# Pair products with the weights stationary, selector sums, and a fourth group of tables looked up by one-hot

**Profiler page.** The page is one execution under the profiler, slowest core; times in us unless marked ns, Lnnn a source line. Parts: engine busy times, 40 slices in busy tenths (PEclk is TensorE's granted clock), DMA queues, the critical chain, the costliest instruction groups (busy, mean ns, idle before and its releaser), DMA issues.

```text
span 159.9 us, 2385 instructions; the slowest of 8 cores (151.7 to 159.9 us)
## 1 busy us (share of the span) xinstructions
PE 142.8 (89%) x874; PEld 100.1 (63%) x874; DVE 92.3 (58%) x111; ACT 35.7 (22%) x202; POOL 53.3 (33%) x60
## 2 busy tenths in 40 slices
PE   2995969897999991799999999999897899999994
PEld 2763646663667660567667857878563276688993
DVE  1534490969886983073669967473541677559010
ACT  3000120122011000102128531211187310380021
POOL 0504224724453422446353744473544000000000
PEclk9999985589569999557999999999999689999999
DMA  2955432230332794000000001000100000000000
GB/s 30 208 171 175 142 124 29 70 90 12 90 90 36 195 312 90 28 12 8 8 12 10 8 8 16 4 14 10 13 6 12 2 4 0 0 0 4 0 0 0
DMA packets 6373, 8.18 MB, mean 51 GB/s; under 512 B 2361, under 2 KB 3911, under 8 KB 6362
## 3 DMA queue, kind: packets, MB, share of 16 engines
q1 hardware_dynamic: 4278, 7.04, 15.7%
q0 software_dynamic: 1792, 0.92, 4.1%
q10 hardware_dynamic: 292, 0.07, 0.2%
HBM read 8.03 MB, written 0.00 MB: 50 GB/s over the span
## 4 chain that ended last, share of the span: by engine, by line
PE 53%; DMA 32%; issue 6%; POOL 3%; ACT 3%; another core or an unknown queue 2%; DVE 1%; SPq 0%; POOLq 0%
DMA emb<-in_tbl,idx 29%; PE t_ps L931 20%; PE sum_ps L853 16%; PE side_ps L964 5%; PE t_ps L863 4%; PE side_ps L915 3%; POOL emb L649 3%; DMA idx<-in_ids 2%; PE side_ps L968 1%; PE t_ps L1017 1%; PE t_ps L901 1%; ACT prod_d L690 1%; ACT x_t L666 1%; DVE prod_blk L829 1%
## 5 line engine op out<-in xcount | busy, mean ns | idle before, releaser
L649 POOL DMA_INDIRECT emb<-in_tbl,idx x56 | 53.1, 947 | 68.6 <-DMA emb<-in_tbl,idx 56.2
L829 DVE TENSOR_TENSOR prod_blk<-t_ps,emb_e 128x768 f32<-128x768 f32 (+10 forms) x64 | 49.9, 819 | 30.7 <-PE t_ps L931 28.5
L931 PE MATMUL t_ps<-w,x_t 32*128 32x384 f32 (+12 forms) x304 | 50.2, 532 | 2.4 <-DVE prod_blk L829 1.9
L853 PE MATMUL sum_ps<-ident,prod_blk 128*128 128x128 f32 x320 | 44.7, 293 | 0.0
L853 PEld LDWEIGHTS sum_ps<-ident,prod_blk 128*128 128x128 f32 x320 | 38.4, 151 | 10.0 <-issue 8.7
L931 PEld LDWEIGHTS t_ps<-w,x_t 32*128 32x128 f32 x304 | 21.9, 206 | 17.1 <-issue 13.0
L901 PE MATMUL t_ps<-look,hot 125*128 125x256 f32 x48 | 19.0, 563 | 3.2 <-DMA look<-in_tbl_look 1.9
L901 PEld LDWEIGHTS t_ps<-look,hot 125*128 125x128 f32 x48 | 13.1, 287 | 8.0 <-DMA look<-in_tbl_look 3.3
L673 ACT COPY emb_e<-emb 128x128 f32<-128x128 f32 (+1 forms) x22 | 8.4, 420 | 37.8 <-DVE emb L796 23.1
L829 DVE TENSOR_TENSOR prod_d<-t_ps,emb 128x640 f32<-128x640 f32 (+2 forms) x12 | 11.0, 931 | 6.7 <-PE t_ps L931 4.3
L690 ACT ACTIVATE prod_d<-prod_d 128x32 f32<-128x32 f32 x66 | 14.1, 218 | 2.7 <-DVE prod_d L829 1.9
(11 more groups left out here) (37 smaller groups left out, 40.0 us busy)
## 6 DMA issues: line engine op xcount, KB each, us to landing
w<-in_w_quads SPq DMA_DIRECT2D x10, 320.0 KB, 10.2
look<-in_tbl_look SPq DMA_DIRECT2D x3, 500.0 KB
w<-in_w SPq DMA_DIRECT2D x5, 256.0 KB
emb<-in_tbl,idx POOLq DMA_INDIRECT x56
w<-in_W_top SPq DMA_DIRECT2D x1, 512.0 KB
w<-in_w SPq DMA_DIRECT2D x1, 212.0 KB
w<-in_w SPq DMA_DIRECT2D x1, 100.0 KB
ident<-in_ident ACTq DMA_DIRECT2D x1, 64.0 KB, 1.9
```

What stands on the lines that cost most here:

```text
L649: pool.indirect_dma_start(out=emb[t][:, f * E:(f + 1) * E], out_offset=None, in_=tables[f], in_offset=bass.IndirectOffsetOnAxis(ap=idx[t][ ...
L829: dve.tensor_tensor(dst, tv, xj, ALU.mult).then_inc(prod_done, 1)
L853: m = pe.matmul(sum_ps[0:n, k % SUMS, :], blk_view(k)[:, e, 0:n], ident[:, :], start=(e == 0), stop=(e == E - 1), is_transpose=True)
L931: m = pe.matmul(t_ps[:, plan.slot["step", g], x * BANK:x * BANK + cols], x_t[row:row + E, t, i // QUADS, :], w[row:row + E, a:a + cols], s ...
```

**Timings so far.**

- Time, median of 3: 161.94 us (160.56 to 164.3)
- Profiled execution, its own time: 161.67 us
- Its span, slowest of 8 cores: 159.9 us (the others 151.7 to 157.0)
- PE matmuls busy: 142.8 us, 89%, x874
- PE weight loads busy: 100.1 us, 63%
- VectorE busy: 92.3 us, 58%, x111
- ScalarE busy: 35.7 us, 22%, x202
- GpSimd busy: 53.3 us, 33%, x60
- Share of the chain that ended last: PE 53%, DMA 32% (gathers 29%)

**Reference program.**

```python
def reference(dense_ctx, ids, tbl_0, ..., tbl_39, W_top1, b_top1, W_top2, b_top2, W_top3, L0_rec_bilinear_matrices):
    e = jnp.stack([tbl_0[ids[:, 0]], ..., tbl_39[ids[:, 39]]], axis=1)        # (2048, 40, 32)
    iidx, jidx = jnp.triu_indices(40, k=1)
    z = jnp.einsum('bpd,pde,bpe->bp', e[:, iidx, :], L0_rec_bilinear_matrices, e[:, jidx, :])   # (2048, 780)
    h = jnp.concatenate([z, dense_ctx], axis=1)
    h = jnp.maximum(h @ W_top1 + b_top1, 0.0)      # 796 -> 512
    h = jnp.maximum(h @ W_top2 + b_top2, 0.0)      # 512 -> 256
    return h @ W_top3                              # 256 -> 1
```

**Patch.** Both tiles are now done together, 256 samples wide. The bilinear matrices are stationary (32 rows of one field x 128 columns, the matrices of four partner fields), the turned vectors of that field move. A step covers one field and one or two blocks of four partners; VectorE multiplies with `x_t` itself, and a selector (`pick`, 128 x 32) adds the 32 elements of each of the four pairs by a product into 32 rows of PSUM, in one of four column quarters. Sixteen tables are looked up by one-hot (four of 1,250 rows are new), with the table rows stationary, in column quarters, accumulated over 8 or 10 parts; no mask and no fold are left. 48 gathers remain, the two tiles in turn. The order of the work is written out by hand.

```diff
+QUAD = P // E
+NQ = NF // QUAD
+TRING = 5
+HRING = 8
+PRING = 12
+SMALL = (((4, 9, 10, 14), 8), ((16, 23, 27, 32), 8), ((33, 35, 38, 39), 8), ((1, 5, 7, 12), 10))
+HALVES = (NQ - 1,)
...
+    PE = ("cast*2 look*8 step*1 cast*1 step*2 look*8 sum*1 step*2 cast*1 step*2 look*8 sum*6 step*4 look*8",
+          "step*2 look*2 sum*2 step*5 sum*4 step*3 tr*1 sum*4 step*5 sum*5 step*4 tr*1 sum*4 step*2 tr*1 step*7",
+          "sum*3 step*4 sum*8 step*4 h1*1 step*4 sum*12 step*4 h1*1 tr*1 step*4 sum*4 step*5 sum*4 step*4 sum*6",
+          "step*3 sum*4 step*4 tr*1 sum*4 step*5 sum*3 step*4 h1*1 tr*2 h1*1 step*4 sum*7 step*5 sum*8 step*9",
+          "sum*5 step*5 sum*3 step*4 sum*8 step*4 sum*10 h1*3")
+    DVE = ("hot*12 mult*2 hot*5 mult*1 hot*4 mult*3 hot*2 mult*1 hot*7 mult*1 hot*2 mult*1 hot*2 mult*106",)
+    ACT = ("ids*2 stack*1 ids*1 stack*1 ids*1 stack*5 zsave*1 stack*2 zsave*1 stack*2 zsave*2",)
...
+        t_ps = psum("t_ps", [P, TRING, BANK])
+        z_ps = psum("z_ps", [P, BANK])
+        h1_ps = psum("h1_ps", [P, 2, BANK])
...
+            load_w(LQ)
+            for q in range(LQ + 1, NQ):
+                wait_row(sp, (q - LQ - 1) * QUAD * TILES + 2)
+                load_w(q)
...
             for k in range(TILES * NFG):
+                f, t = divmod(k, TILES)
+                ahead = 1 if k % 4 == 0 else LANES
                 for old in range(max(k - LANES, 0), k - ahead + 1):
                     wait_row(pool, old)
                 pool.indirect_dma_start(
...
+                if what == "hot":
+                    q, c = n
+                    k = NLOOK[q, c]
+                    if c == 0:
+                        dve.wait_ge(ids_spread, q + 1)
+                    if k >= HRING:
+                        dve.wait_ge(look_made, k - HRING + 1)
+                    dve.tensor_scalar(hot[0:LROWS, k % HRING, :], ids_all[0:LROWS, q, :],
+                                      ramp[0:LROWS, RAMP[EACH[q]] + c:RAMP[EACH[q]] + c + 1],
                                       None, ALU.is_equal).then_inc(hot_done, 1)
                 else:
+                    k, = n
+                    s = steps[k]
+                    wait_stack(dve, s.q, plan.part_of(s.q, QUAD - 1 if s.q in s.bs else s.r))
+                    dve.wait_ge(t_ready, k + 1)
+                    if k >= PRING:
+                        dve.wait_ge(summed, k - PRING + 1)
+                    dve.tensor_tensor(prod[:, k % PRING, 0:s.n * B], t_ps[:, plan.slot["step", k], 0:s.n * B],
+                                      x_t[:, s.bs[0]:s.bs[0] + s.n, :].rearrange("p q b -> p (q b)"),
+                                      ALU.mult).then_inc(prod_done, 1)
...
                 elif what == "look":
...
+                    for x in range(QUAD):
+                        i = pe.matmul(t_ps[x * E:(x + 1) * E, plan.slot["look", q, c], 0:B],
+                                      look[q][0:LROWS, x, c * E:(c + 1) * E],
+                                      hot[0:LROWS, k % HRING, x * B:(x + 1) * B], start=c == 0, stop=c == EACH[q] - 1)
+                    i.then_inc(look_made, 1)
                 elif what == "tr":
+                    q, part = n
+                    hi = 2 if q in HALVES and part == 0 else QUAD
+                    k = plan.gathers_to(q, hi)
+                    for x in range(k - LANES, k):
+                        wait_row(pe, x)
...
                 elif what == "step":
+                    k, = n
+                    s = steps[k]
+                    pe.wait_ge(w_in[s.q], 16)
+                    wait_stack(pe, s.q, plan.part_of(s.q, s.r))
+                    wait_banks(("step", k))
+                    a = s.r * E
+                    for x, col in enumerate(s.cols):
+                        i = pe.matmul(t_ps[:, plan.slot["step", k], x * B:(x + 1) * B],
+                                      w[a:a + E, col:col + P], x_t[a:a + E, s.q, :], start=True, stop=True)
+                    i.then_inc(t_ready, 1)
                 elif what == "sum":
+                    k, = n
+                    s = steps[k]
+                    pe.wait_ge(prod_done, k + 1)
...
+                    for x, (slot, half) in enumerate(s.z):
+                        g, j = slot % QUAD, slot // QUAD % (SLOTS // QUAD) * QUAD
+                        key = slot // SLOTS, g
+                        lo, n = (0, 2 * B) if half is None else (half * B, B)
+                        i = pe.matmul(z_ps[g * E:(g + 1) * E, lo:lo + n], pick[:, E - QUAD - j:2 * E - QUAD - j],
+                                      prod[:, k % PRING, x * B:x * B + n],
+                                      start=plan.z_first[key] == (k, x), stop=plan.z_last[key] == (k, x))
+                    i.then_inc(summed, 1)
```

More of the change, by code:

```diff
@@ L16 @@
 from contextlib import ExitStack
-from itertools import zip_longest
 import numpy as np
@@ L57 @@
+NL = LQ * QUAD
 NFG = NF - NL
[L58 to L102, removed]
@@ L105 @@
-class Plan:
[L111 to L148, removed]
+FIELDS = [f for fields, _ in SMALL for f in fields]
@@ new lines, with __init__ @@
+FIELDS += [f for f in range(NF) if f not in FIELDS]
+EACH = [each for _, each in SMALL]
+KINDS = sorted(set(EACH))
+LOOKS = [(q, c) for q in range(LQ) for c in range(EACH[q])]
+NLOOK = {what: k for k, what in enumerate(LOOKS)}
+RAMP = {each: sum(x for x in KINDS if x < each) for each in KINDS}
+HALVES = (NQ - 1,)
+SLOTS = 32
+FILLS = 3
+class Step:
+    def __init__(self, q, r, bs):
+        self.q, self.r, self.bs = q, r, bs
+        self.n = len(bs)
+        self.cols = [(q * (q + 1) // 2 + b) * P for b in bs]
+        self.z = []
@@ L165, in __init__ @@
[L165 to L258, removed]
@@ L260, in __init__ @@
-        counts = {"zt": self.kz, "h1": self.kc, "h2": M1 * M2, "y": M2}
-        self.mlp_count = [counts[what] for what, _ in MLP]
+        for q in range(NQ):
+            rows = [(0, 1), (2, 3)] if q in HALVES else [tuple(range(QUAD))]
+            for part in rows:
+                rounds = -(-(q + 1) // 2)
+                for p in range(rounds):
+                    for r in part:
+                        last = q if r < QUAD - 1 else q - 1
+                        bs = [b for b in (2 * p, 2 * p + 1) if b <= last]
+                        if bs:
+                            steps.append(Step(q, r, bs))
+            if q in HALVES:
+                mine = [s for s in steps if s.q == q]
+                late = [s for s in mine if q in s.bs and s.r < 2]
+                steps = [s for s in steps if s.q != q] + [s for s in mine if s not in late] + late
@@ new lines, in __init__ @@
+        self.steps = steps
+        self.ns = len(steps)
+        slot, half = 0, None
+        for s in steps:
+            if half is not None and half // SLOTS != slot // SLOTS:
+                half = None
+            if slot < SLOTS * FILLS and s.n == 2:
+                s.z = [(slot, None)]
+                slot += 1
+            elif s.n == 1 and half is not None:
+                s.z = [(half, 1)]
+                half = None
+            elif s.n == 1 and slot < SLOTS * FILLS:
+                s.z = [(slot, 0)]
+                half = slot
+                slot += 1
+            else:
+                for _ in s.bs:
+                    s.z.append((slot, 0))
+                    slot += 1
@@ new lines, in __init__ @@
+        self.chunks = 2 * FILLS + 1
+        assert slot - SLOTS * FILLS <= SLOTS
+        self.fills = FILLS + 1
+        self.fill_of = lambda n: n // SLOTS
+        self.fill_last = [max(k for k, s in enumerate(steps) if any(n // SLOTS == f for n, _ in s.z))
+                          for f in range(self.fills)]
+        first, last = {}, {}
+        for k, s in enumerate(steps):
+            for x, (n, _) in enumerate(s.z):
+                key = n // SLOTS, n % QUAD
+                first.setdefault(key, (k, x))
+                last[key] = (k, x)
@@ new lines, in __init__ @@
+        self.z_first, self.z_last = first, last
+        self.rows = [[None] * P for _ in range(self.chunks)]
+        for s in steps:
+            for x, b in enumerate(s.bs):
+                n, h = s.z[0] if len(s.z) == 1 else s.z[x]
+                half = x if h is None else h
+                c = 2 * (n // SLOTS) + half
+                row = n % QUAD * E + n // QUAD % (SLOTS // QUAD) * QUAD
+                for j in range(QUAD):
+                    i, o = s.q * QUAD + s.r, b * QUAD + j
+                    if b < s.q or j > s.r:
+                        assert self.rows[c][row + j] is None
+                        self.rows[c][row + j] = (i, o)
@@ L262, in __init__, with part_of, gathers_to @@
+        every = [(min(p), max(p)) for c in self.rows for p in c if p]
+        assert sorted(every) == [(i, j) for i in range(NF) for j in range(i + 1, NF)]
+        self.parts = []
+        for q in range(LQ, NQ):
+            self.parts += [(q, 0, 2), (q, 2, 4)] if q in HALVES else [(q, 0, 4)]
         self.plan_orders()
+    def part_of(self, q, r):
```

(261 more changed lines are left out.)

583 lines of the change are left out of this document (96 added, 487 removed).

**Effect.** New time over old: 1.037, so slower.

The changed kernel takes 167.43 us (median of 4 runs, 165.6 to 168.83), against 161.58 us before: 1.037 times the time, 95% interval 1.020 to 1.053. It is slower. The profiled execution took 167.61 us and its slowest core has a span of 165.8 us. This ratio and every time of the experiments further down come from undisturbed runs, in which neither die was held at a lower clock than the other.

The account below looks back on a forecast made before the run. PE (104 us overlapped plus about 30 us, 134 us) or the gathers (last landing near 107 us) were to bound the kernel. With the work behind the last transpose: 136 to 140 or 147 us; predicted 141 us, between 126 and 158 us.

Parts of the forecast that it names:

- the sum for the end: End of the kernel: last gather landing or PE's own work, then the work behind the last transpose; 136 to 147 us.
- 147 us if the gathers gate: Last gather lands near 107 us, then steps, sums, layer 1 parts, final layers and store follow; 147 us.
- 136 to 140 us if PE does: End of the kernel if PE's own work, about 134 us in all, sets it; 136 to 140 us.
- column quarters that do not overlap: Selector sums and lookups on PE cost 155 us alone, kernel about 215 us; slower overall had chance 0.14.
- PE's work: Pair products 94, selector sums 94, lookups 61 us unshared; 104 us at overlap 2.4, plus about 30 us: 134 us.
- VectorE: Products 73 us and 34 one-hots up to 43 us: at most 116 us, close behind PE.
- Gathers: 48 gathers, one per 2.1 us from 5.2 us: last starts at 104 us, lands near 107 us.
- Work behind the last transpose: 31 steps and 41 sums 27 us at overlap 2.4, three layer 1 parts 5 us, final layers and store 8 us.
- the strongest rival: From the experiments: gathers set the end, and the wait for layer 1 weights only stands in front; no chance given.

**Why the prediction was wrong.**

**The main cause** of the measured time is one wait. The first part of layer 1 on PE waits until all seven chunks of its weights have landed, though it uses the first; the last four chunks are issued behind a load that is held back until the 35th of the 48 gathers has landed. PE stood idle for 14.4 to 20.2 us on the eight cores, from 71.1 to 91.3 us on the slowest. With each part waiting for its own chunk, and nothing else changed, the kernel took 153.97 us instead of 167.43 us; the kernel before took 158.33 us beside the first and 161.58 us beside the second. With the wait kept and the loads issued early, from 38 us on, it took 153.34 us. The two edits share only that the wait no longer holds PE.

The kernel before waits for the full count of these weights as well, but there the wait cost nothing: none of PE's waits on its slowest core is for them. The seven loads were issued from 51.5 us on, and layer 1 of the first tile began at 96.3 us, 41 us after the last of them went out:

```profile
51.50 3.35 SPq L630 DMA_DIRECT2D w<-in_w  x7
...
L964 PE MATMUL side_ps<-zt,w x56: 272/275/377, 96.3 to 109.6; 128*128 128x128 f32 x40, 106*128 106x128 f32 x8, 50*128 50x128 f32 x8
```

The change brought the work forward to 71 us and put the last four loads back to 83 us.

**The forecast was 141 us (126 to 158), faster with 0.80; measured were 167.43 us, slower.** Its step that failed is the sum for the end: "147 us if the gathers gate, 136 to 140 us if PE does". It let PE wait for gathers alone and put the wait for the layer 1 weights at nothing; that wait measured 14.4 to 20.2 us. These loads and the semaphore that PE waits on are in the change, though not in the printed part of the diff, and they were not followed from issue to use. Nor was this among the ways in which the time could end on the other side: that was column quarters that do not overlap, at about 215 us (its own terms, 155 + 39 + 30, make 224 us).

**What the forecast got right**

- *PE's work.* It put pair products, selector sums and lookups at 249 us unshared (0.224 us for each pass of 256 columns) and 104 us with an overlap of 2.4. Measured busy: 49.0 + 34.3 + 19.6 = 102.9 us. That the sum fits so well is in part luck: its terms were 39, 39 and 25 us, and their errors cancel. By kind: the pair products in row quarters 94/49.0 = 1.9 times, less than the 2.7 read before the change; the sums in column quarters 94/34.3 = 2.7; the lookups 61/19.6 = 3.1. The page "TensorEngine Tiling (Array Packing)" of the Trainium skill, section "Theoretical Speedup", gives up to 4 times where the small dimension is at most 32; this trace agrees with the direction and stays under the limit.
- *VectorE.* At most 116 us were forecast; 90.9 us were measured. The products of 512 columns took 0.683 us each, as forecast from 0.681 us; the one-hots 0.746 us instead of the bound of 1.28 us, which was read from one with PSUM as its source.
- *Gathers.* The start of the last was put at 104 us; on the eight cores it came at 103.0 to 109.8 us, on the slowest at 107.9 us.
- *Work behind the last transpose.* 40 us were forecast. From the last transposes, at 128.9 us on the slowest core, to the end of the span, at 165.8 us, it is 37 us. Here too errors cancel: steps and sums took 22.6 us instead of 27 us (their 270 passes make 60 us unshared, not 64 us), but four parts of layer 1 stand there, not three, and took 7.1 us instead of 5 us.

**What the wait cost beside the idle time.** After 20 us without work PE's granted clock stood at 0.50, the 1.2 GHz level, until about 99 us. The 16 instructions of layer 1 that come first took 7.4 us; in the kernel without the wait, at a granted clock of 1.00, they took 3.8 us.

**Why some 20 us of lost time were worth 13.5 us.** One core tells it, core 1, whose span went from 165.6 us with the wait to 152.1 us without. The first two lines are from the changed kernel, the third from the one in which each part of layer 1 waits for its own chunk:

```profile
94.32 3.75 PE L454 MATMUL h_ps<-dense_t,w_dense 16*128 16x256 f32 x8 [18.12 <-DMA w<-in_w]
103.61 2.78 PE L522 MATMUL z_ps<-prod,pick 128*32 128x512 f32 x24
...
80.57 2.78 PE L522 MATMUL z_ps<-prod,pick 128*32 128x512 f32 x24
```

The same sums come 23.0 us earlier, mostly by 18.1 us of idle time and the work at the lower clock behind it. But now PE overtakes the gathers: it stood still for 6.25 us before the last transposes, which came 2.5 us after the start of the last gather at 110.9 us, and for 1.0 us before earlier ones, and behind the 6.25 us its clock was at 0.50 again for about 4 us. What is left of the 23.0 us at the end is 13.5 us. Leaving out the last eight gathers as well gave 145.5 us in one run, 8.5 us less. With the wait in place, leaving them out gave 167.66 us against 167.43 us, so nothing was won. That also tells the strongest rival from the cause: the gathers fill a third of the chain that ended last because the held load waits for one of them, not because the end waits for the last of them.

**What is left between 141 and 154 us.** The branch of the forecast in which the gathers gate said 147 us, with the last one landing near 107 us. Without the wait it landed near 113 us on the slowest core, and 38.7 us followed to the end of the span; the time is 1.9 us longer than the span. So the gathers were about 6 us later than forecast. Why they are later was not tried and stays open; 1.1 MB more are loaded in all (9.30 MB against 8.18 MB).

**What to carry to other kernels.**

When a change moves work earlier, list for each wait of that work what it waits for, where that load is issued and what is queued in front of it: here the work of layer 1 came at 71 us and a quarter of a megabyte would have done, but the semaphore counted the whole tensor. Give pieces that are used one by one a semaphore each; the page "DMA: Bandwidth & Descriptors" of the Trainium skill, section "Why a DMA increments its semaphore by 16 and not by 1", says that a partial count on a shared semaphore does not tell which piece has landed, which no run here shows. A third of the chain in one line does not make that line the cause: the test is to shorten it, and eight gathers fewer gained nothing while the wait was there. A sum of busy times and one limit does not bound the end: here a wait that cost nothing before came to cost up to 20 us, as the work moved forward and its loads moved back.

**What the runs showed of the hardware.**

In this kernel products in column quarters overlap more than those in row quarters: 272 lookup passes of 256 columns (125 x 32 stationary) took 19.6 us, 0.072 us each, and the 420 pair product passes in row quarters (32 x 128 stationary) 49.0 us, 0.117 us each, where a pass of the kernel before that shares the array with nothing (125 x 128 stationary) took 0.224 us. A one-hot comparison of 125 x 1024 fp32 numbers on VectorE took 0.746 us from SBUF in the changed kernel and 1.277 us from PSUM in the one before. Behind an idle stretch of 20 us PE's granted clock was 0.50, and the first 16 instructions took 3.6 us longer than at 1.00.
